# First layer normalisation in finer steps: gate products interleaved with gate sums, a second square-sum product for the root, scaled quarters handed over one by one

## Chip, cores, metric

One Trainium2 chip, all 8 cores, one program on each; every core works on one of the eight images. The time is the device time of the slowest core in microseconds (us), the median of several runs.

## What is computed

Two layers in a row on x of shape (8, 64, 64, 16), float32. The change lies at the seam between them, in the last step of the first layer and the first step of the second:

```python
# layer 0, end: two gates per pixel and channel
w = sigmoid(conv1x1(relu(conv1x1(context))))
alpha_tan, alpha_norm = split(w, 2)
x = (alpha_tan + alpha_norm) * x
# layer 1, start: normalise over the 16 channels, then a 2-D Fourier transform
mu  = mean(x, -1);  var = mean((x - mu)**2, -1)
h   = pw((x - mu) * rsqrt(var + 1e-3) * g1 + b1, w_te, b_te)
F   = fft2(h)          # mixed per frequency, gelu, inverse transform, residual
# then a second normalisation, a depthwise 3x3, gelu, a projection, residual
```

The oriented pooling of layer 0, and everything behind the transform, is not touched.

## The kernel before

The program is written engine by engine: each engine's function lists its instructions in the order in which they run, and engines wait for each other on named semaphores. Nothing is planned by a scheduler, so the order in the code is the order on the chip.

An image lies with 128 partitions (64 rows y, twice: channels 0 to 7 and 8 to 15) and 512 elements in each (64 columns x, 8 channels). The tensors of the seam are `tg` (tanh of the gates, two per element), `sq` (a scratch tile, first for the gate sum and later for the squares), `x2` (the product with the image), `xc` (x2 less its mean), `st` (rows of 64 per-pixel statistics), and `zq` (the normalised image, laid out as four quarters of two channels each, each channel's 64 columns side by side). In the profile, `xc`, `sq` and `zq` carry the name kept, `tg` carries prod, and `x2` carries x, because they are views of larger tiles.

The seam runs in this order, line numbers in brackets:

- ScalarE takes tanh of the gates in two halves of 32 columns [604].
- VectorE adds the two gates of each half [788], then multiplies each half by the image [791], then sums each half over its 8 channels into st row 0 [794].
- TensorE multiplies st row 0 by the constant `half_mean` (`channel_sums`), which adds the two partition halves and spreads the mean, into part of bank 2.
- VectorE subtracts the mean by halves [805], ScalarE squares by halves [612], VectorE sums the squares by halves [810], TensorE multiplies that sum by `half_mean` (`square_sums`) into another part of bank 2.
- VectorE adds epsilon into st row 3 [813], ScalarE takes the reciprocal root of row 3 into row 4 [615], and VectorE refines it by one Newton step in three instructions [816, 817, 818].
- VectorE multiplies `xc` by the root, two quarters of `zq` at a time [820], and TensorE starts the transform along y (the `Y_ps` loop), which waits for `zq_made` ahead of each quarter `cq`.

The same Python function `norm(i, ...)` on VectorE and on ScalarE also writes the second normalisation (i = 1), further down.

On TensorE, `keep_clock(n)` issues n products of zeros into an unused bank, so that the engine is not idle while it waits. `KEEP_NORM[0]` holds three counts: ahead of the channel sums, ahead of the square sums, and ahead of the Y loop. A float32 product of this kernel shows as two loads of weights (PEld) and two MATMUL rows (PE) in the trace, called passes here; `keep_clock(8)` is 16 passes.

GpSimd (POOL) sets several tiles to zero at the start and, at the seam, adds a bias to x2 for the residual of layer 1 [516]. Nearly all of TensorE's instructions carry line 860, that of the helper `mm`.

Of the kernel before, what the change touches and what calls it, by code (L numbers as in the profile page):

```python
# [9 lines left out]
ACT = mybir.ActivationFunctionType  # L10
# [3 lines left out]
H, W, C = 64, 64, 16  # L14
HID, KR, GATE = 32, 8, 32
P = 128
# [19 lines left out]
EPS = 1e-3  # L36
# [20 lines left out]

PIECES = [(6, 0, 8, 0), (7, 0, 4, 1), (4, 4, 4, 1)]
KEEP_Z = 5
KEEP_START, KEEP_TURN, KEEP_NEAR, KEEP_PART, KEEP_NORM = 10, 4, 1, (2, 1), ((8, 6, 8), (4, 2, 6))  # L60

CHANNEL_OF = [CH * h + 2 * q + c for q in range(4) for h in range(2) for c in range(2)]

# [183 lines left out]
def oriented_mixer(nc, win_in, img_in, zeros_in, edges_in, front_in, place_in, turn_in, late_in, masks_in, spec_in, out,  # L247
                   front_at, place_at, turn_at, late_at, masks_at, spec_at):
    with ExitStack() as ctx:
        def sb(name, *shape):  # L250
            return ctx.enter_context(nc.sbuf_tensor(name, list(shape), F32))
# [3 lines left out]
        def S(name):  # L255
            if name not in sems:
                sems[name] = ctx.enter_context(nc.semaphore(name))
            return sems[name]
# [5 lines left out]
        def K(name):  # L264
            for at, tile in ((front_at, front_sb), (place_at, place_sb), (turn_at, turn_sb), (late_at, late_sb), (masks_at, masks_sb), (spec_at, spec_sb)):
                if name in at:
                    r, c, n = at[name]
                    return tile[0:r, c:c + n]
            raise KeyError(name)
# [31 lines left out]
        x2 = sb("x2", P, W, CH)  # L301
        st = sb("st", P, 8, W)
# [13 lines left out]
        zq = spare[:, 1536:2048].rearrange("p (q c x) -> p q c x", q=4, c=2)  # L316
# [4 lines left out]
        hb1, dcrow = sb("hb1", HID, P), sb("dcrow", P, P)  # L321
        feg, cw = sb("feg", P, HID), sb("cw", P, 3, PX, HID)
        hb2, edge_w = sb("hb2", P, HID), sb("edge_w", P, PX, HID)
        touch, clock_zeros = sb("touch", P, 1), sb("clock_zeros", P, P)

        bank = [ctx.enter_context(nc.psum_tensor(f"bank{i}", [P, BANK], F32)) for i in range(8)]
        acc, red, gate_ps = bank[0], bank[2], [bank[6], bank[1]]
# [14 lines left out]
        far_ps = {1: taps_of(3, 0, 4), 2: taps_of(1, 0, 3), 3: taps_of(3, 0, 2), 4: taps_of(3, 4, 1)}  # L342
        rT_ps = [bank[2], bank[5]]
        ln_ps = [[red[:, 256 + 128 * i + 64 * j:256 + 128 * i + 64 * j + 64] for j in range(2)] for i in range(2)]

        Y_ps, F_ps, FT_ps = [[bank[0], bank[1]], [bank[7], bank[3]]], [[bank[5], bank[6]], [bank[7], bank[3]]], [[bank[0], bank[1]], [bank[5], bank[6]]]
        G_ps, Z_ps, P_ps = [[bank[4], bank[7]], [bank[0], bank[1]]], [bank[5], bank[6]], [[bank[3], bank[4]], [bank[7], bank[1]]]
# [74 lines left out]
        def _(pl):  # L422
# [7 lines left out]


            pl.memset(projp[:, :, :], 0.0).then_inc(S("projp_clear"), 1)
            pl.memset(z2[:, :, :], 0.0).then_inc(S("tail_clear"), 1)
            pl.memset(zT[:, :, :], 0.0).then_inc(S("tail_clear"), 1)
            pl.memset(dcrow[:, :], 0.0).then_inc(S("dcrow_clear"), 1)
# [78 lines left out]
            bias = lambda name: K(name).unsqueeze(1).to_broadcast([P, W, CH])  # L514
# [4 lines left out]
        def _(act):  # L519
# [86 lines left out]
            def norm(i):  # L606

                act.activation(touch[:, :], clock_zeros[:, 0:1], ACT.Abs_reciprocal_sqrt, bias=1.0)
                for h in range(2):
                    half = slice(32 * h, 32 * h + 32)  # L610
                    act.wait_ge(S(f"ln{i}_centred"), h + 1)
                    act.activation(sq[:, half, :], xc[:, half, :], ACT.Square).then_inc(S(f"ln{i}_squared"), 1)

                act.wait_ge(S(f"ln{i}_var"), 1)
                act.activation(st[:, 4, :], st[:, 3, :], ACT.Abs_reciprocal_sqrt).then_inc(S(f"ln{i}_root"), 1)  # L615
                act.activation(touch[:, :], clock_zeros[:, 0:1], ACT.Gelu)

            norm(0)

            results(act, copy, 0, "Y", Y_out)  # L620
# [7 lines left out]
            for ri in range(2):  # L628
                Z_out(copy, 1, 1, ri).then_inc(S("Z_sb1"), 1)
            results(act, copy, 0, "P", P_out)  # L630
            norm(1)
            act.wait_ge(S("tail_clear"), 2)
            for b in range(2):
# [10 lines left out]
        def _(v):  # L644
            step_n = 0

            def step(ins):
                nonlocal step_n
                ins.then_inc(S("dve_step"), 1)
                step_n += 1  # L650
                v.wait_ge(S("dve_step"), step_n)
# [103 lines left out]
            for s in PRODUCTS:  # L755
                a, b = TILES[s]
# [27 lines left out]
            halves = [slice(32 * h, 32 * h + 32) for h in range(2)]  # L784
            v.wait_ge(S("img_loaded"), 16)
            for h, half in enumerate(halves):
                v.wait_ge(S("tg_sb"), h + 1)
                v.scalar_tensor_tensor(out=sq[:, half, :], in0=tg[:, half, 0, :], scalar=2.0, in1=tg[:, half, 1, :], op0=ALU.add, op1=ALU.add).then_inc(S("tg_summed"), 1)
            for h, half in enumerate(halves):
                v.wait_ge(S("tg_summed"), h + 1)  # L790
                v.scalar_tensor_tensor(out=x2[:, half, :], in0=sq[:, half, :], scalar=0.5, in1=img[:, half, :], op0=ALU.mult, op1=ALU.mult).then_inc(S("x2_made"), 1)  # L791
            for h, half in enumerate(halves):
# [6 lines left out]
            def norm(i, have, dst, src, wide, done):  # L799


                v.wait_ge(S(f"ln{i}_ps"), 1)
                for h in range(2):
                    half = slice(32 * h, 32 * h + 32)
                    v.scalar_tensor_tensor(out=xc[:, half, :], in0=across(ln_ps[i][0][:, half]), scalar=-1.0, in1=have[:, half, :],
                                           op0=ALU.mult, op1=ALU.add).then_inc(S(f"ln{i}_centred"), 1)
                for h in range(2):
                    half = slice(32 * h, 32 * h + 32)
                    v.wait_ge(S(f"ln{i}_squared"), h + 1)
                    v.tensor_reduce(st[:, 2, half], sq[:, half, :], AX_X, ALU.add).then_inc(S(f"ln{i}_square_sum"), 1)  # L810
                v.wait_ge(S(f"ln{i}_ps"), 2)
                ve, y0, a, b, y = (st[:, n, :] for n in range(3, 8))
                v.tensor_scalar(ve, ln_ps[i][1], EPS, None, ALU.add).then_inc(S(f"ln{i}_var"), 1)  # L813

                v.wait_ge(S(f"ln{i}_root"), 1)
                step(v.tensor_tensor(a, y0, y0, ALU.mult))  # L816
                step(v.scalar_tensor_tensor(out=b, in0=a, scalar=-0.5, in1=ve, op0=ALU.mult, op1=ALU.mult))  # L817
                step(v.scalar_tensor_tensor(out=y, in0=b, scalar=1.5, in1=y0, op0=ALU.add, op1=ALU.mult))  # L818
                for d, xs in dst:
                    v.tensor_tensor(d, src(xs), wide(y, xs), ALU.mult).then_inc(S(done), 1)  # L820


            norm(0, x2, [(zq[:, a:a + 2].rearrange("p q c x -> p q x c"), slice(a, a + 2)) for a in (0, 2)],
                 lambda qs: xc[:, :, :].rearrange("p x (q c) -> p q x c", c=2)[:, qs],
                 lambda y, qs: y.unsqueeze(1).unsqueeze(3).to_broadcast([P, 2, W, 2]), "zq_made")

            copy = v.tensor_copy
            results(v, copy, 1, "Y", Y_out)
# [10 lines left out]
            for q in range(2):  # L839
# [5 lines left out]
            v.wait_ge(S("tail_clear"), 2)  # L845

            norm(1, x1, [(z2[:, 1 + a:1 + b, :], slice(a, b)) for a, b in ((0, W // 2 + 1), (W // 2 + 1, W))], lambda xs: xc[:, xs, :],
                 lambda y, xs: across(y[:, xs]), "z2_made")
            for b in range(2):
# [9 lines left out]
        def _(pe):  # L859
            mm = lambda o, l, rhs, start=True, stop=True: pe.matmul(o, l, rhs, start=start, stop=stop, skip_group_check=True)  # L860

            def keep_clock(n, unused=bank[1]):

                for _ in range(n):
                    mm(unused[:, 0:P], clock_zeros[:, :], clock_zeros[:, :])
# [158 lines left out]
            def square_sums(i):  # L1024
                keep_clock(KEEP_NORM[i][1], bank[(5, 1)[i]])
                pe.wait_ge(S(f"ln{i}_square_sum"), 2)
                mm(ln_ps[i][1], K("half_mean"), st[:, 2, :]).then_inc(S(f"ln{i}_ps"), 1)

            pe.wait_ge(S("spec_loaded"), 16)
            channel_sums(0, 1)  # L1030
            square_sums(0)

            keep_clock(KEEP_NORM[0][2], bank[5])
            half_rows = lambda h: slice(64 * h, 64 * h + 64)
            for cq in range(4):
                pe.wait_ge(S("zq_made"), cq // 2 + 1)
                for c in range(2):
                    for ri in range(2):
                        ins = mm(Y_ps[cq // 2][cq % 2][half_rows(ri), P * c:P * c + P], zq[:, cq, c, :], K("dft_y")[:, P * ri:P * ri + P])
                if cq % 2:  # L1040
                    ins.then_inc(S("Y_ps"), 1)
# [58 lines left out]
            for w in range(NW):  # L1100
                for h in range(2):
                    rows, at = slice(64 * h, 64 * h + 64), 64 * (w // 8) + 32 * h
                    own = f_late if w >= 12 else f_ps
                    mm(own[at:at + 32, 64 * (w % 8):64 * (w % 8) + 64], x1[rows, PX * w:PX * w + PX, :].rearrange("p x c -> p (x c)"), K("ident")[rows, rows], w % 8 == 0 or w == 12, False)
            square_sums(1)

            keep_clock(KEEP_NORM[1][2])
# [51 lines left out]
```

## Time and profile before

| | |
|---|---|
| median of 3 runs | 90.91 us (90.85 to 91.09) |
| the profiled execution | 90.93 us |
| span of its slowest core, core 2 | 89.1 us (all cores: 87.9 to 89.1) |
| busy share of PE / DVE / ACT / POOL | 92% / 53% / 42% / 33% |
| share of the chain that ended last: PE / DVE / ACT | 83% / 8% / 3% |
| granted TensorE clock, mean of core 2 | 1.000 |

The span runs from the first to the last instruction of a core; the remaining 1.8 us of the time lie around it. A busy TensorE is not the same as a TensorE at work: the products of zeros count as busy. So the share of the chain by engine says less than the chain in order of time, which lists step by step what released what. PE means TensorE's matrix products, PEld its loads of weights, DVE is VectorE, ACT is ScalarE.

### The profile page before, as it was taken

The numbers are of one execution on the slowest core, as the hardware profiler recorded it, in microseconds if no ns is written. First come the engines' busy times: TensorE is split into PE (matmuls) and PEld (weight loads), VectorE is DVE, ScalarE is ACT, GpSimd is POOL, SyncE is SP. The second block draws the span as 40 slices with busy tenths as digits, with TensorE's granted clock in tenths as the row PEclk, the third lists the DMA queues.
The fourth block names the chain that finished last, engine by engine and source line by source line (L and its number), as shares of the span: only waits on it lengthen the run. The fifth ranks groups of instructions, "written<-read, shape, count | busy, mean of one in ns | idle before, by whom it ended". The sixth has DMA issues, their size and how long they took to land.

```text
span 89.1 us, 2118 instructions; the slowest of 8 cores (87.9 to 89.1 us)
## 1 busy us (share of the span) xinstructions
PE 81.7 (92%) x882; PEld 55.4 (62%) x882; DVE 47.5 (53%) x120; ACT 37.4 (42%) x78; POOL 29.2 (33%) x52
## 2 busy tenths in 40 slices
PE   5998999999999999999997899879999999899950
PEld 5964975535545423336766799744999898845410
DVE  0000686999999999950118664640282864530320
ACT  4102238495899005010348362647432735523130
POOL 7400089979982989338302300000000000000000
PEclk9999999999999999999999999999999999999999
DMA  1989700220000000000000000000000000000022
GB/s 29 245 211 277 244 26 6 40 56 0 0 4 7 0 0 7 0 0 7 0 0 0 0 0 7 0 0 0 7 0 0 0 7 0 0 7 0 0 59 59
DMA packets 2286, 2.91 MB, mean 33 GB/s; under 512 B 1168, under 2 KB 1424, under 8 KB 2276
## 3 DMA queue, kind: packets, MB, share of 16 engines
q1 hardware_dynamic: 2132, 2.68, 11.9%
q8 instruction: 7, 0.11, 0.5%
q10 hardware_dynamic: 144, 0.09, 0.4%
q14 instruction: 3, 0.02, 0.1%
HBM read 2.49 MB, written 0.28 MB: 31 GB/s over the span
## 4 chain that ended last, share of the span: by engine, by line
PE 83%; DVE 8%; ACT 3%; issue 2%; ACTq 0%
PE bank L860 82%; DVE st L810 1%; DVE x L791 1%; DVE st L794 1%; PE bank L1055 1%; DVE kept L820 1%; ACT prod L604 1%; ACT prod L520 1%; ACT st L615 1%; ACT hid L528 1%; DVE st L816 1%; DVE st L817 1%; DVE st L818 1%; DVE st L813 1%; ACT prod L641 1%
## 5 line engine op out<-in xcount | busy, mean ns | idle before, releaser
L860 PE MATMUL bank<-clock_zeros 128*128 128x128 f32 x114 | 17.8, 310 | 1.0 <-DVE clock_zeros L653 1.0
L860 PEld LDWEIGHTS bank<-clock_zeros 128*128 128x128 f32 x114 | 15.7, 216 | 2.5 <-issue 1.2
L860 PE MATMUL bank<-near_diff,turn_c 64*64 64x512 f32 x60 | 16.6, 594 | 0.0
L860 PE MATMUL bank<-near_sum,turn_c 64*64 64x512 f32 x60 | 16.6, 594 | 0.0
L860 PEld LDWEIGHTS bank<-near_sum,turn_c 64*64 64x64 f32 x60 | 6.4, 132 | 6.5 <-issue 4.8
L860 PE MATMUL bank<-prod,place_c 128*64 128x512 f32 x40 | 9.2, 600 | 0.0
L767 DVE TENSOR_TENSOR prod<-kept,bank 128x512 f32<-128x512 f32 x12 | 7.8, 678 | 0.0
L520 ACT ACTIVATE prod<-bank 128x256 f32<-128x256 f32 (+1 forms) x10 | 4.3, 428 | 7.8 <-PE bank L860 6.9
L860 PE MATMUL bank<-near_sum,place_c 64*64 64x512 f32 x16 | 7.4, 602 | 0.1
L520 ACT ACTIVATE kept<-bank 128x512 f32<-128x512 f32 x12 | 6.8, 594 | 1.4 <-PE bank L860 1.4
L860 PE MATMUL bank<-projp,turn_c 64*64 64x512 f32 x16 | 7.3, 605 | 0.0
L860 PE MATMUL bank<-spec_c,prod 128*64 128x64 f32 (+1 forms) x224 | 7.1, 222 | 0.2 <-DVE prod L368 0.2
L860 PEld LDWEIGHTS bank<-spec_c,prod 128*64 128x64 f32 (+1 forms) x224 | 6.6, 129 | 0.4 <-ACT prod L520 0.3
L860 PEld LDWEIGHTS bank<-near_diff,turn_c 64*64 64x64 f32 x60 | 6.5, 132 | 0.0
L860 PE MATMUL bank<-zT,cw 112*128 112x256 f32 (+1 forms) x18 | 5.7, 459 | 0.1
L860 PEld LDWEIGHTS bank<-prod,place_c 128*64 128x64 f32 x40 | 2.6, 136 | 4.9 <-issue 4.0
L860 PEld LDWEIGHTS bank<-zT,cw 112*128 112x128 f32 x18 | 3.2, 189 | 2.6 <-issue 2.4
L379 DVE COPY prod<-bank 64x256 f32<-64x256 f32 x6 | 2.5, 420 | 4.3 <-PE bank L860 4.2
L860 PEld LDWEIGHTS bank<-late_w,prod 128*128 128x128 f32 x32 | 3.6, 192 | 0.8 <-ACT prod L626 0.8
L767 DVE TENSOR_TENSOR prod<-bank,weights 128x512 f32<-128x512 f32 x6 | 4.1, 682 | 0.0
L444 POOL TENSOR_TENSOR near_sum<-projp 128x512 f32<-128x512 f32 x1 | 1.3, 1262 | 8.3 <-ACT projp L520 8.3
L441 POOL TENSOR_TENSOR near_diff<-projp 128x512 f32<-128x512 f32 x3 | 3.8, 1275 | 0.0
(166 smaller groups left out, 134.3 us busy)
## 6 DMA issues: line engine op xcount, KB each, us to landing
late_w<-in_late SPq DMA_DIRECT2D x1, 720.0 KB, 6.9
spec_c<-in_spec SPq DMA_DIRECT2D x1, 416.0 KB, 6.7
win<-in_win SPq DMA_DIRECT2D x2, 198.0 KB, 3.4
turn_c<-in_turn SPq DMA_DIRECT2D x1, 256.0 KB, 5.5
img<-in_img SPq DMA_DIRECT2D x1, 256.0 KB, 6.2
out<-prod SPq DMA_DIRECT2D x2, 128.0 KB, 2.3
border<-border_scratch SPq DMA_DIRECT2D x2, 72.0 KB, 2.8
front_w<-in_front ACTq DMA_DIRECT2D x1, 89.0 KB, 3.5
```

The costliest lines, as they stand in the source:

```text
L379: return copy(dst, Z_ps[q][64 * kxh:64 * kxh + 64, :].rearrange("p (n r c i) -> p n r c i", n=8, r=2, i=2)[:, :, ri])
L441: pl.tensor_tensor(near_diff[:, n - 1, :], shifted(n), shifted(-n), ALU.subtract).then_inc(S("far_added"), 1)
L444: pl.tensor_tensor(near_sum[:, 0, :], shifted(1), shifted(-1), ALU.add).then_inc(S("next_added"), 1)
L520: copy = lambda dst, src, **kw: act.activation(dst, src, ACT.Copy, **kw)
L528: act.activation(hid[:, :, :].rearrange("p j y -> p (j y)"), conv_ps, ACT.Relu, bias=K("b3")).then_inc(S("hid_sb"), 1)
L604: act.activation(tg[:, 32 * h:32 * h + 32, :, :].rearrange("p x s c -> p (x s c)"), gate_ps[h][:, :], ACT.Tanh, scale=0.5).then_inc(S("tg_ ...
L615: act.activation(st[:, 4, :], st[:, 3, :], ACT.Abs_reciprocal_sqrt).then_inc(S(f"ln{i}_root"), 1)
L641: act.activation(yout[64:P, 256:512], f_late[64:P, 256:512], ACT.Identity, bias=K("b_fp")[64:P, :]).then_inc(S("y_sb1"), 1)
L767: v.tensor_tensor(pixels(prod[:, 1 + s, :]), pixels(turned), by_channel(weight), ALU.mult).then_inc(S("prod_made"), 1)
L791: v.scalar_tensor_tensor(out=x2[:, half, :], in0=sq[:, half, :], scalar=0.5, in1=img[:, half, :], op0=ALU.mult, op1=ALU.mult).then_inc(S(" ...
L794: ins = v.tensor_reduce(st[:, 0, half], x2[:, half, :], AX_X, ALU.add)
L860: mm = lambda o, l, rhs, start=True, stop=True: pe.matmul(o, l, rhs, start=start, stop=stop, skip_group_check=True)
```

## The change

Four edits, all around the first normalisation.

1. VectorE: the gate sum and the product of a half now stand in one loop. The order was sum 0, sum 1, product 0, product 1; it is now sum 0, product 0, sum 1, product 1.
2. The square sum is multiplied by `half_mean` twice: first into a new place `root_ps` in bank 6, then, as before, into bank 2. ScalarE takes the reciprocal root straight from `root_ps`, with epsilon as the activation's bias (a new tile `eps`, set by POOL at the start). VectorE still adds epsilon to its own copy for the Newton step, and now waits for that addition before the Newton step begins.
3. `zq` is made in three pieces: quarter 0, quarter 1, quarters 2 and 3 together. The Y loop waits for one piece more at each of its first three quarters.
4. The products of zeros ahead of the Y loop go from 8 to 6.

```diff
-KEEP_START, KEEP_TURN, KEEP_NEAR, KEEP_PART, KEEP_NORM = 10, 4, 1, (2, 1), ((8, 6, 8), (4, 2, 6))
+KEEP_START, KEEP_TURN, KEEP_NEAR, KEEP_PART, KEEP_NORM = 10, 4, 1, (2, 1), ((8, 6, 6), (4, 2, 6))
...
+        root_ps = bank[6][:, 0:64]
...
             pl.memset(projp[:, :, :], 0.0).then_inc(S("projp_clear"), 1)
+            pl.memset(eps[:, :], EPS).then_inc(S("eps_made"), 1)
...
-                act.wait_ge(S(f"ln{i}_var"), 1)
-                act.activation(st[:, 4, :], st[:, 3, :], ACT.Abs_reciprocal_sqrt).then_inc(S(f"ln{i}_root"), 1)
+                if i == 0:
+                    act.wait_ge(S("eps_made"), 1)
+                    act.wait_ge(S("root_ps"), 1)
+                    act.activation(st[:, 4, :], root_ps, ACT.Abs_reciprocal_sqrt, bias=eps[:, :]).then_inc(S("ln0_root"), 1)
+                else:
+                    act.wait_ge(S("ln1_var"), 1)
+                    act.activation(st[:, 4, :], st[:, 3, :], ACT.Abs_reciprocal_sqrt).then_inc(S("ln1_root"), 1)
...
                 v.scalar_tensor_tensor(out=sq[:, half, :], ...).then_inc(S("tg_summed"), 1)
-            for h, half in enumerate(halves):
                 v.wait_ge(S("tg_summed"), h + 1)
                 v.scalar_tensor_tensor(out=x2[:, half, :], ...).then_inc(S("x2_made"), 1)
...
                 v.tensor_scalar(ve, ln_ps[i][1], EPS, None, ALU.add).then_inc(S(f"ln{i}_var"), 1)
+                v.wait_ge(S(f"ln{i}_var"), 1)
                 v.wait_ge(S(f"ln{i}_root"), 1)
                 step(v.tensor_tensor(a, y0, y0, ALU.mult))
...
-            norm(0, x2, [(zq[:, a:a + 2].rearrange("p q c x -> p q x c"), slice(a, a + 2)) for a in (0, 2)],
+            norm(0, x2, [(zq[:, a:b].rearrange("p q c x -> p q x c"), slice(a, b)) for a, b in ((0, 1), (1, 2), (2, 4))],
...
                 pe.wait_ge(S(f"ln{i}_square_sum"), 2)
+                if i == 0:
+                    mm(root_ps, K("half_mean"), st[:, 2, :]).then_inc(S("root_ps"), 1)
                 mm(ln_ps[i][1], K("half_mean"), st[:, 2, :]).then_inc(S(f"ln{i}_ps"), 1)
...
             for cq in range(4):
-                pe.wait_ge(S("zq_made"), cq // 2 + 1)
+                pe.wait_ge(S("zq_made"), min(cq, 2) + 1)
```

## Rows read from the trace of the kernel before

**Rows 1.** Cores: span and mean granted TensorE clock, of the slowest core.

```profile
core 2: 89.1 us, clock 1.000
```

**Rows 2.** Chain that ended last, at the seam: start us, duration us, what.

```profile
46.60 0.61 ACT prod L604
...
47.23 0.42 DVE kept L788
...
48.32 0.67 DVE st L794 x2
...
51.69 0.24 DVE st L813
...
51.95 0.27 ACT st L615
...
52.24 0.24 DVE st L816
...
53.02 0.62 DVE kept L820
...
53.69 3.86 PE bank L860 x96
```

**Rows 3.** Timeline, gate sums, products and channel sums: start us, us, engine, line.

```profile
46.44 0.42 DVE L788 SCALAR_TENSOR_TENSOR kept<-prod 128x256 f32<-128x256 f32 x1 [2.02 <-ACT prod L604]
47.57 0.42 DVE L791 SCALAR_TENSOR_TENSOR x<-kept,img 128x256 f32<-128x256 f32 x1
47.91 0.42 DVE L791 SCALAR_TENSOR_TENSOR x<-kept,img 128x256 f32<-128x256 f32 x1
48.24 0.41 DVE L794 TENSOR_REDUCE st<-x 128x32 f32<-128x256 f32 x1
```

**Rows 4.** Timeline of TensorE, square-sum product, products of zeros, and a later back-to-back pair.

```profile
46.48 2.05 PE L860 MATMUL bank<-clock_zeros 128*128 128x128 f32 x16
...
51.22 0.43 PE L860 MATMUL bank<-st,spec_c 128*128 128x64 f32 x2 [0.36 <-DVE st L810]
51.49 2.00 PE L860 MATMUL bank<-clock_zeros 128*128 128x128 f32 x16
...
71.15 0.56 PE L860 MATMUL bank<-st,spec_c 128*128 128x64 f32 x4
```

**Rows 5.** Timeline, POOL: its first wait for another engine, and its addition at the seam.

```profile
11.57 1.26 POOL L444 TENSOR_TENSOR near_sum<-projp 128x512 f32<-128x512 f32 x1 [8.27 <-ACT projp L520]
...
48.40 1.32 POOL L516 TENSOR_TENSOR kept<-x,late_w 128x512 f32<-128x512 f32 x1 [5.29 <-DVE x L791]
```

**Rows 6.** Timeline of ScalarE, load of the root's function table.

```profile
47.22 1.28 ACT L608 ACT_TABLE_LOAD   x1
```

**Rows 7.** One line's instructions: an activation of 128x64 from PSUM with a bias.

```profile
L531 ACT ACTIVATE th<-bank,half_b x1: 313/313/313, 9.2 to 9.2; 128x64 f32<-128x64 f32 x1
```

**Rows 8.** Timeline, the scaling into quarters, and a copy with a like layout.

```profile
53.02 0.61 DVE L820 TENSOR_TENSOR kept<-kept,st 128x256 f32<-128x256 f32 x1
53.47 0.62 DVE L820 TENSOR_TENSOR kept<-kept,st 128x256 f32<-128x256 f32 x1
57.57 0.58 DVE L362 COPY prod<-bank 128x256 f32<-128x256 f32 x1 [0.34 <-PE bank L860]
```

**Rows 9.** One line's instructions, by length: min/median/max ns, first and last start.

```profile
L816 DVE TENSOR_TENSOR st<-st x2: 226/226/227, 52.2 to 74.8; 128x64 f32<-128x64 f32 x2
L820 DVE TENSOR_TENSOR z<-kept,st x2: 408/420/433, 75.6 to 76.0; 128x264 f32<-128x264 f32 x1, 128x248 f32<-128x248 f32 x1
```

**Rows 10.** Timeline, the Y loop.

```profile
53.69 1.97 PE L860 MATMUL bank<-spec_c,kept 128*64 128x128 f32 x32 [0.19 <-DVE kept L820]
```

**Rows 11.** Stretches of core 5: us, PE, PEld, DVE, ACT, POOL busy, granted clock.

```profile
46.00:50.00 4.00, 3.15 (x27) 2.76 (x25) 3.24 (x9) 2.20 (x4) 1.33 (x1) 1.00 0.00 0
50.00:54.00 4.00, 3.81 (x46) 3.62 (x48) 2.39 (x7) 2.13 (x4) 0.00 (x0) 1.00 0.02 4
```

**Rows 12.** Timeline, the first products of zeros of the kernel.

```profile
1.04 4.63 PE L860 MATMUL bank<-clock_zeros 128*128 128x128 f32 x20 [1.04 <-DVE clock_zeros L653]
```

More of the change, by code:

```diff
@@ L323, in oriented_mixer @@
         hb2, edge_w = sb("hb2", P, HID), sb("edge_w", P, PX, HID)
-        touch, clock_zeros = sb("touch", P, 1), sb("clock_zeros", P, P)
+        touch, clock_zeros, eps = sb("touch", P, 1), sb("clock_zeros", P, P), sb("eps", P, 1)
         bank = [ctx.enter_context(nc.psum_tensor(f"bank{i}", [P, BANK], F32)) for i in range(8)]
@@ L820, in norm @@
                     v.tensor_tensor(d, src(xs), wide(y, xs), ALU.mult).then_inc(S(done), 1)
-            norm(0, x2, [(zq[:, a:a + 2].rearrange("p q c x -> p q x c"), slice(a, a + 2)) for a in (0, 2)],
+            norm(0, x2, [(zq[:, a:b].rearrange("p q c x -> p q x c"), slice(a, b)) for a, b in ((0, 1), (1, 2), (2, 4))],
                  lambda qs: xc[:, :, :].rearrange("p x (q c) -> p q x c", c=2)[:, qs],
-                 lambda y, qs: y.unsqueeze(1).unsqueeze(3).to_broadcast([P, 2, W, 2]), "zq_made")
+                 lambda y, qs: y.unsqueeze(1).unsqueeze(3).to_broadcast([P, qs.stop - qs.start, W, 2]), "zq_made")
             copy = v.tensor_copy
```

## The prediction

> **What bounds the kernel now.** I read the cores first: the slowest spans 89.1 us at a mean granted clock of 1.000 [rows 1], and the profiled execution took 90.93 us, so 1.8 us lie outside the span and are taken as fixed. The median of the three runs is 90.91 us; the sum made against 90.93 needs no correction worth naming. Then the chain of waits in order of time. The page puts 83% of it on TensorE, but at the seam it alternates: ScalarE's second tanh ends at 47.21, and from there to the Y loop at 53.69 the chain runs through one small VectorE or ScalarE instruction after another [rows 2], each starting 0.02 to 0.05 us after the one before. TensorE works on products of zeros in that time. So these 6.5 us are a latency, and every link shortened there moves the Y loop. From 53.69 the chain is TensorE's or directly fed by it to the end; nothing in it comes from POOL or a DMA, so an earlier Y loop should move everything behind it by the same amount.
>
> **Part 1, product right behind its sum.** Sum 0 ends at 46.86, then VectorE stands idle until the tanh releases sum 1 at 47.23; product 0 comes only after that, at 47.57, product 1 at 47.91, the first reduction at 48.24 [rows 2, 3]. Two instructions that wait for nothing follow each other at a pitch of 0.34 us though each lasts 0.42 [rows 3]. After the change product 0 starts at about 46.88, in the idle time. Sum 1 can follow from 46.88 + 0.34 = 47.22, which is no later than the tanh lets it, so it stays at 47.23 and ends at 47.65. Product 1 now waits for that end and starts at 47.67 instead of 47.91: 0.24 us gained. The reductions follow at 48.00 and 48.34, and the second ends at 48.75 instead of 48.99. What could hide this gain: TensorE's 16 passes of zeros ahead of the channel sums, which are through at 48.53 [rows 4], 0.22 us before the new end, so they cover nothing. POOL's addition waits for both products and starts 0.24 us earlier too; it moves along the reductions, which it already ran beside [rows 5]: the pair took 0.67 us from 48.32, no more than 0.34 of pitch for the first [rows 2, 3], so I cost that at nothing. ScalarE's table load for the root starts at 47.22 and lasts 1.28 [rows 6]; the squares, its next real work, come over a microsecond later and do not meet it. The lower end of this part: if sum 1 could start only when product 0 has ended (46.88 + 0.42 + 0.02 = 47.32), 0.09 less, 0.15. I take 0.24, because the rows show the overlap.
>
> **Part 2, root from a second product.** Before: the product's result is there at 51.67, VectorE adds epsilon 51.69 to 51.93, ScalarE's root 51.95 to 52.22, Newton from 52.24 [rows 2, 4]. After: TensorE makes `root_ps` first, so ScalarE starts at 51.69. The nearest row for an activation of this size from PSUM with a bias of its own is 0.31 us [rows 7], so the root is there at 52.00 and would allow Newton at 52.02, 0.22 earlier. But VectorE's own addition now waits for the second product, and the added wait puts Newton behind that addition. The second product's price has no row of its own. Low end: four passes in a row take 0.56 against 0.43 for two, 0.13. High end: the next product after this one starts 0.27 behind it (51.22 to 51.49) [rows 4]. Two passes of the stream of zeros, 2 x 2.00 / 16, are 0.25 with the tail of the last pass in it. I take 0.22, close to the high end because that is the same place. The addition then runs from 51.91 to 52.15 and Newton starts at 52.17: a gain of 0.07 (0.16 at the low end, 0.02 at the high one). The farthest bound is a second product that takes as long as a lone one, 0.43: Newton at 52.38, a loss of 0.14. So most of what is taken off the path here comes back as the wait for the second product; what is next late is VectorE's addition, not ScalarE's root. Queued behind the new wait on VectorE is only the Newton step, which needed the addition anyway; in the second normalisation the same wait stands ahead of a later one and costs nothing. The eps tile is one more small fill at the head of POOL, which waits 8.27 us for ScalarE after its fills [rows 5]; nothing feels it. No DMA is moved, and SP's queue is as it was.
>
> **Part 3, quarters one by one.** The two halves of `zq` took 0.61 and 0.62 us, starting 0.45 apart, and TensorE's Y loop started 0.05 after the first was done [rows 2, 8]. A piece of half the length has no row. VectorE's contiguous instructions give 0.226 us for 64 elements and 0.42 for about 256, that is 1.01 ns an element [rows 9]; the strided scaling takes 0.2 us more for 256, and so does a copy that also scatters its result, 0.58 [rows 8]. If the surcharge is per instruction, 128 elements take 0.62 - 128 x 1.01 ns = 0.49 (gain 0.13); if it goes with the elements, the slope is 0.45/256 = 1.76 ns and they take 0.39 (gain 0.23); strictly half would be 0.31 (gain 0.31). I take 0.41, a gain of 0.21, because the pitch of 0.45 itself is 0.11 longer than that of contiguous work, so the surcharge sits in the stream. The later pieces must not come late. The Y loop's 32 passes take 1.97 [rows 10], so it wants quarter 1 about 0.49 after quarter 0 and quarter 2 about 0.98 after. With pitches of 0.25, quarter 1 is done 0.25 and quarters 2 and 3 about 0.71 after quarter 0; both are hidden behind TensorE, with 0.24 and 0.27 to spare. The third instruction, some 0.08 us of VectorE, is hidden by the same cover.
>
> On that slope a page can be weighed against the row. The Trainium skill, Vector Engine (DVE) Microarchitecture Reference, section Measured stream behaviour on trn2, says that a destination which hops with every element streams at 1.71 ns a column instead of 1.05; by the first the piece would take 0.40 us and the sum be 0.53, by the second 0.48 and 0.45. The pitch above leans to the first.
>
> **Part 4, 6 products of zeros instead of 8.** The first pass of zeros comes at 51.49 + 0.22 (second product) - 0.24 (part 1) = 51.47. At 0.125 a pass [rows 4], 12 passes are through at 52.97; the Y loop is now wanted at 53.69 - 0.52 = 53.17. So they do not bind, by 0.20. Sixteen would have ended at 53.47 and given back 0.30. By itself this part is worth nothing; it is the cover of parts 2 and 3.
>
> **Sum.** 0.24 + 0.07 + 0.21 = 0.52 us off the span: 90.93 - 0.52 = 90.41 us. The bounds of the parts (0.15 to 0.24, 0.02 to 0.16, 0.13 to 0.31) give 0.30 to 0.71, that is 90.22 to 90.63.
>
> **The rivals.**
>
> *Fixed costs win.* Sum 1 waits until product 0 has ended and the short piece pays the whole surcharge: 0.15 + 0.07 + 0.13 = 0.35, 90.58 us. For it: none of the shortened instructions has a row. Against it: the overlaps at 47.57 and 47.91 [rows 3]. The Trainium skill, VectorE: DVE Perf Modes, section The DRAIN you can't avoid, has the next instruction held until the pipe is empty, which is this case for sum 1; these two rows disagree, since the second starts before the first has ended.
>
> *The second product is free.* If it ends early enough that the root is the last to come, part 2 is worth 0.22 and the sum 0.67: 90.26 us. The back-to-back passes in 0.56 speak a little for it, the 0.27 at the very place against.
>
> *The second product is dear.* It costs as much as a lone one, part 2 loses 0.14, and the fixed costs come on top: 0.15 - 0.14 + 0.13 = 0.14, 90.79 us, which is no change that can be told. Against it: TensorE streams without gaps everywhere else.
>
> *The clock falls (slower).* TensorE is kept awake at the seam by zeros, and the change takes 4 passes out and puts 2 in. If the granted clock fell to the lower of its two levels (1.2 of 2.4 GHz) around 51 us, the zeros would go at the pace of the kernel's very first ones, 20 passes in 4.63, 0.23 each [rows 12] (I take that as the slow pace, an estimate): 12 passes end at 51.47 + 2.78 = 54.25 instead of letting the Y loop in at 53.17, and the loop itself takes twice 1.97. That is 1.08 + 1.97, 93.5 us; it decides as soon as a stretch between 49 and 58 us shows less than 1.00. Against it: core 5 had TensorE busy for only 3.15 of the 4 us from 46 to 50, and the granted clock stayed at 1.00 there and in the next 4 us [rows 11]; the change also shortens the idle time ahead of the channel sums and leaves that ahead of the Y loop at about 0.2.
>
> **How the numbers follow.** Forecast 0.58, fixed costs 0.16, free product 0.07, dear product 0.13, clock 0.06. A measurement of this kernel tells about 0.3% (0.27 us) from no change. Faster by more than that: the first three, 0.81. Within it: 0.13. Slower: 0.06. The range takes in the first three with the bounds of the parts, and the dear product's 90.79: 90.15 to 90.80 us. The likeliest time is 90.41.
>
> **What would show it.** Part 1: product 0 at 46.9, product 1 at 47.7, the reductions through 0.24 earlier against the tanh. Part 2: ScalarE's root 0.02 behind the first product and over before VectorE's addition ends; Newton released by VectorE, not by ScalarE. Part 3: a first piece of about 0.41, the Y loop without a gap between its quarters. Part 4: TensorE idle for 0.1 to 0.3 us ahead of the Y loop, and the rest of the chain unchanged in length. It would be wrong if sum 1 comes after 47.3, if the zeros run up to the Y loop, if the Y loop stalls for quarter 1, or if any granted clock falls.

## Result and profile after

The changed kernel takes 90.44 us (median) against 90.88 us for the kernel before in the same series; the ratio is 0.995, 95% interval 0.993 to 0.9969. That is 0.45 us faster (0.005 x 90.88). The forecast was 90.41. In some executions one core shows a lower clock and the time is some per cent longer; the ratios leave these out (the medians do not), and no line shown is from such a core.

The slowest core of the profiled execution:

```profile
core 1: 88.9 us, clock 1.000
```

Its span is only 0.2 us shorter than that of before [rows 1]: in this execution the second tanh ends at 47.37 (timeline of ScalarE, next fence) instead of 47.21 [rows 2], and ahead of the tanh the change adds only POOL's fill of the eps tile. So the change has to be read from the tanh on.

```profile
46.77 0.60 ACT L607 ACTIVATE prod<-bank 128x512 f32<-128x512 f32 x1 [0.27 <-PE bank L868]
```

The chain of waits of the changed kernel at the seam, core 1: start us, duration us, what.

```profile
46.61 0.43 DVE kept L796
...
47.07 0.42 DVE x L798
47.49 0.35 DVE kept L796
...
47.86 0.42 DVE x L798
48.29 0.67 DVE st L801 x2
...
51.18 0.67 PE bank L868 x4
...
51.88 0.23 DVE st L820
...
52.14 0.23 DVE st L824
...
52.92 0.39 DVE kept L828
...
53.35 3.86 PE bank L868 x96
```

From the second tanh's end to the Y loop it is 53.35 - 47.37 = 5.98 us; before it was 53.69 - 47.21 = 6.48 [rows 2]. VectorE's own timeline has the start of sum 1, which the chain gives only from the end of product 0 on:

```profile
47.41 0.42 DVE L796 SCALAR_TENSOR_TENSOR kept<-prod 128x256 f32<-128x256 f32 x1
```

All eight cores show 5.98 or 5.99 here and 6.48 or 6.49 before. This length, called the seam below, repeats to 0.02 us from core to core and from run to run, so it tells apart what the times (uncertain by 0.2 to 0.4%) can't. Three things are to be seen in the chain: product 0 (47.07) now stands between the two sums; ScalarE's root has left the chain, and VectorE's own addition [L820] stands where the root stood; the first piece of the scaling [L828] takes 0.39 where the first half took 0.62.

The root itself, in the timeline of ScalarE, and the products in that of TensorE:

```profile
51.72 0.31 ACT L620 ACTIVATE st<-bank,eps 128x64 f32<-128x64 f32 x1 [1.04 <-PE bank L868]
```

```profile
51.18 0.66 PE L868 MATMUL bank<-st,spec_c 128*128 128x64 f32 x4 [0.36 <-DVE st L817]
51.68 1.56 PE L868 MATMUL bank<-clock_zeros 128*128 128x128 f32 x12
53.35 1.97 PE L868 MATMUL bank<-spec_c,kept 128*64 128x128 f32 x32
```

Two square-sum products take 0.66 where one took 0.43 [rows 4]: the second costs 0.23. The 12 passes of zeros end at 53.24, 0.11 ahead of the Y loop. The loop's 32 passes take 1.97, as before [rows 10]: no gap between the quarters. The granted clock stayed at 1.00 (a stretch of core 1, columns as in rows 11):

```profile
50.00:54.00 4.00, 3.52 (x36) 3.14 (x36) 2.95 (x10) 2.47 (x5) 0.00 (x0) 1.00 0.01 2
```

One thing was not foreseen, and lies 20 us further down. The second normalisation, which the change should not touch in time, got longer. Its chain in the kernel before, and then in the changed kernel:

```profile
74.53 0.27 ACT st L615
...
74.82 0.24 DVE st L816
```

```profile
74.20 0.27 ACT st L623
74.47 0.03 issue
74.49 0.02 DVEq L823
74.51 0.04 issue
74.56 0.23 DVE st L824
```

From the start of the root to the Newton step it is 0.36 us instead of 0.29; on all eight cores the Newton step starts 0.09 to 0.10 after the root's end instead of 0.02 to 0.03. DVEq is VectorE's sequencer: the wait for the root has become a step of its own there, because the change put a second wait (for the addition) in front of the same instruction. From the Y loop to that root it is 20.85 us in both kernels, within 0.01. So the balance is 6.48 - 5.98 = 0.50 us gained at the seam and 0.07 given back, 0.43 in all, against 0.45 by the ratio.

### The profile page after: what moved, and what is told of

Same layout as the page of the kernel before. It is cut to its first block, busy times and chain, and to the rows that moved or that the text cites. A ratio compares the mean times of both kernels' runs of the same rounds, so it can differ in the third digit from the quotient of the medians.

```text
span 88.9 us, 2119 instructions; the slowest of 8 cores (87.6 to 88.9 us)
## 1 busy us (share of the span) xinstructions
PE 81.5 (92%) x880; PEld 55.3 (62%) x880; DVE 47.6 (54%) x121; ACT 37.5 (42%) x78; POOL 29.2 (33%) x53
## 4 chain that ended last, share of the span: by engine, by line
PE 77%; DVE 8%; DMA 5%; ACT 3%; issue 2%; SPq 0%; DVEq 0%; ACTq 0%
PE bank L868 77%; DMA win<-in_win 5%; DVE x L798 1%; DVE kept L796 1%; DVE st L817 1%; DVE st L801 1%; PE bank L1065 1%; ACT prod L607 1%; ACT prod L523 1%; ACT hid L531 1%; DVE st L826 1%; DVE st L825 1%; DVE st L820 1%; ACT prod L649 1%; DVE st L824 1%
## 5 line engine op out<-in xcount | busy, mean ns | idle before, releaser
L868 PEld LDWEIGHTS bank<-clock_zeros 128*128 128x128 f32 x110 | 15.2, 217 | 2.5 <-issue 1.2
```

## Experiments

Three theories stood at the start. **Links**: every link of the seam counts by its own length, 0.21 (part 1) + 0.06 (part 2) + 0.23 (part 3), with the zeros as a bound that must stay out of the way. **Root**: taking the addition out of ScalarE's way is what gains, the rest is hidden. **Zeros**: the 8 products of zeros were in the way, and cutting them to 6 is the gain. All times are against the kernel before, in the same series.

### One part alone

**Part 1 alone.**

```diff
-            for h, half in enumerate(halves):
                 v.wait_ge(S("tg_summed"), h + 1)
                 v.scalar_tensor_tensor(out=x2[:, half, :], ...
```

> The kernel before with the products interleaved with the gate sums, and nothing else. Theory (every link of the seam counts by its own length): second product 0.45 us after the start of sum 1 instead of 0.68, second reduction over 1.56 us after the second tanh instead of 1.78, Y loop 6.26 us after it instead of 6.48; the time falls by 0.2 us, about 90.7. Rival (the whole gain is the root's shortcut, the rest hidden): seam still 6.48, no change.

Measured: ratio 0.9975 (0.9955 to 0.9996), 90.68 us. The second tanh ends at 46.82 + 0.60 = 47.42 and the chain then shows

```profile
47.91 0.42 DVE x L790
48.34 0.67 DVE st L793 x2
...
53.71 3.86 PE bank L859 x96
```

so the reductions are through 1.59 after the tanh by this view, and the seam is 6.29. Part 1 is worth 0.2, as Links has it; Root falls.

**Part 2 alone**, with 8 products of zeros and halves of zq as before.

```diff
+        root_ps = bank[6][:, 0:64]
...
+            pl.memset(eps[:, :], EPS).then_inc(S("eps_made"), 1)
...
+                    act.wait_ge(S("eps_made"), 1)
+                    act.wait_ge(S("root_ps"), 1)
+                    act.activation(st[:, 4, :], root_ps, ACT.Abs_reciprocal_sqrt, bias=eps[:, :]).then_inc(S("ln0_root"), 1)
...
+                v.wait_ge(S(f"ln{i}_var"), 1)
...
+                if i == 0:
+                    mm(root_ps, K("half_mean"), st[:, 2, :]).then_inc(S("root_ps"), 1)
```

> The kernel before with the second square-sum product, the root from it and the added wait; halves of zq and 8 products of zeros as before. Theory: Newton begins 0.96 us after the product starts instead of 1.02, released by VectorE's own addition, but the zeros now begin 0.23 us later and end about 53.72 against a wanted 53.63, so the Y loop starts no earlier: seam 6.45 to 6.55 us, no change of time. Rival (the root's shortcut carries the gain): seam shorter by 0.2 us or more, about 90.65.

Measured: ratio 1.0 (0.9981 to 1.0019), 90.98 us; seam 6.45 us. TensorE's timeline shows who holds the Y loop (the view ends inside the loop, so its last line counts only some of the 32 passes):

```profile
51.46 2.00 PE L869 MATMUL bank<-clock_zeros 128*128 128x128 f32 x16
53.39 0.88 PE L869 MATMUL bank<-spec_c,kept 128*64 128x128 f32 x12
```

The loop starts before the modelled end of the zeros (53.46): it waits for TensorE, not for VectorE. Of part 2's 0.06 the zeros leave 0.03, and the second normalisation takes 0.07. Part 2 by itself gains nothing.

**Part 3 alone**, with 8 products of zeros.

```diff
-            norm(0, x2, [(zq[:, a:a + 2]..., slice(a, a + 2)) for a in (0, 2)],
+            norm(0, x2, [(zq[:, a:b]..., slice(a, b)) for a, b in ((0, 1), (1, 2), (2, 4))],
...
-                pe.wait_ge(S("zq_made"), cq // 2 + 1)
+                pe.wait_ge(S("zq_made"), min(cq, 2) + 1)
```

> The kernel before with zq in three pieces and the Y loop's finer waits; 8 products of zeros as before. Theory: first piece 0.39 us instead of 0.61, Y loop 0.22 us earlier, just as the zeros end (53.49): seam 6.24 to 6.30 us, time lower by 0.2, about 90.7. Rival (the 8 zeros bind at once): seam 6.40 or more, gain under 0.1.

Measured: ratio 0.9958 (0.9929 to 0.9988), 90.71 us; seam 6.26. The zeros end where the loop starts, and just do not bind: a loop that they hold starts 0.07 ahead of their modelled end (the run before this one, 53.39 against 53.46), here it is 0.03 (53.13 against 51.16 + 2.00), and 0.05 after the end of the first piece (52.69 + 0.39), as in the kernel before:

```profile
51.16 2.00 PE L860 MATMUL bank<-clock_zeros 128*128 128x128 f32 x16
53.13 1.09 PE L860 MATMUL bank<-spec_c,kept 128*64 128x128 f32 x16
```

**Part 4 alone.**

```diff
-KEEP_START, ..., KEEP_NORM = ..., ((8, 6, 8), (4, 2, 6))
+KEEP_START, ..., KEEP_NORM = ..., ((8, 6, 6), (4, 2, 6))
```

> The kernel before with 6 instead of 8 products of zeros ahead of the Y loop, nothing else. Theory: TensorE idles 0.7 us ahead of the Y loop instead of 0.2, seam 6.48 us as before, no change of time. Rival (the zeros were in the way all along, and cutting them is the gain): seam shorter by 0.2 to 0.5, 90.4 to 90.7.

Measured: ratio 1.0 (0.9984 to 1.0015); seam 6.48. TensorE (core 3) simply idles longer ahead of the loop, 0.63 us instead of 0.19 [rows 10 have the loop of before]:

```profile
51.46 1.56 PE L860 MATMUL bank<-clock_zeros 128*128 128x128 f32 x12
53.65 1.97 PE L860 MATMUL bank<-spec_c,kept 128*64 128x128 f32 x32 [0.63 <-DVE kept L820]
```

Zeros falls as a cause.

**The whole change with 8 products of zeros** (part 4 undone).

> The changed kernel with 8 products of zeros ahead of the Y loop again. Theory: the 16 passes begin 0.50 us behind the square-sum product and last 2.00, so they end 0.33 behind the point where the Y loop started in the changed kernel; a loop that is held has started up to 0.07 before that modelled end. Seam (second tanh to Y loop) 6.24 to 6.31 us instead of 5.98, time about 90.7. Rival (parts 1 to 3 alone carry the gain): seam 5.98, time 90.44.

Measured: ratio 0.9983 (0.9954 to 1.0011), 90.70 us; seam 6.24. The 16 passes stand in the way:

```profile
51.22 2.00 PE L868 MATMUL bank<-clock_zeros 128*128 128x128 f32 x16
53.15 1.97 PE L868 MATMUL bank<-spec_c,kept 128*64 128x128 f32 x32
```

So part 4 is worth nothing alone (ratio 1.0) and 6.24 - 5.98 = 0.26 us as the cover of the others.

### What part 2 gives back

**The two products in the other order**, VectorE's first.

```diff
-                if i == 0:
-                    mm(root_ps, K("half_mean"), st[:, 2, :]).then_inc(S("root_ps"), 1)
                 mm(ln_ps[i][1], K("half_mean"), st[:, 2, :]).then_inc(S(f"ln{i}_ps"), 1)
+                if i == 0:
+                    mm(root_ps, K("half_mean"), st[:, 2, :]).then_inc(S("root_ps"), 1)
```

> The changed kernel with the two square-sum products in the other order: VectorE's copy first, ScalarE's second. Theory (the second product costs 0.22 to 0.23 wherever it stands): ScalarE's root starts 0.23 later, lasts 0.31 and releases Newton: 1.01 to 1.04 us from product to Newton instead of 0.96, all of part 2 gone, seam 6.04 to 6.06, time 0.06 higher. Rival (the second product is nearly free, and Newton waits for something else, such as the added wait): 0.80 to 0.90 from product to Newton, seam under 5.95.

Measured: ratio 0.9976 (0.9954 to 0.9999), 90.64 us; seam 6.20, and 1.17 us from the product to Newton. That is slower than either theory had it. The chain says why (core 2):

```profile
51.09 0.67 PE bank L868 x4
...
51.78 0.02 ACTq L619
...
51.85 0.32 ACT st L620
...
52.20 0.02 DVEq L823
...
52.26 0.24 DVE st L824
```

ScalarE's root and VectorE's Newton step each start 0.09 after the end of what releases them (51.76 to 51.85, 52.17 to 52.26), through a step of their sequencers (ACTq, DVEq), where the chain of before has 0.02 at both places. Both instructions have two waits in front of them in the changed kernel, and here the one listed second (L619, L823) comes last.

**The added wait moved down one instruction.**

```diff
                 v.tensor_scalar(ve, ln_ps[i][1], EPS, None, ALU.add).then_inc(S(f"ln{i}_var"), 1)
-                v.wait_ge(S(f"ln{i}_var"), 1)
                 v.wait_ge(S(f"ln{i}_root"), 1)
                 step(v.tensor_tensor(a, y0, y0, ALU.mult))
+                v.wait_ge(S(f"ln{i}_var"), 1)
```

> The changed kernel with the added wait moved one instruction down, behind the Newton step's first instruction, which needs the root alone. Theory: that first instruction starts when ScalarE's root is there, 0.85 to 0.88 us after the product instead of 0.96, and the second instruction is no longer held by the addition: seam 5.88 to 5.91 instead of 5.98, time 90.35. Rival (VectorE runs strictly one after the other): Newton as before at 0.96, seam 5.98.

Measured: ratio 0.9917 (0.9891 to 0.9943), 90.16 us, from four runs; seam 5.91, Newton 0.88 after the product. The first Newton instruction is released by the root and overlaps the addition:

```profile
51.63 0.23 DVE L820 TENSOR_SCALAR st<-bank 128x64 f32<-128x64 f32 x1 [0.75 <-PE bank L867]
51.82 0.23 DVE L822 TENSOR_TENSOR st<-st 128x64 f32<-128x64 f32 x1
```

The second normalisation is back at its old length, with no sequencer step:

```profile
73.88 0.27 ACT st L623
...
74.16 0.24 DVE st L822
```

That shows that the added wait was what lengthened the second normalisation.

**One product, no addition.** ScalarE takes the root of twice the variance from bank 2, VectorE adds epsilon inside the Newton step; the factor of minus the root of 2 that is left over goes into the constants of the transform.

```diff
-                    mm(root_ps, K("half_mean"), st[:, 2, :]).then_inc(S("root_ps"), 1)
...
+    t["dft_y"] = -np.sqrt(2.0) * m.reshape(P, -1)
...
+            pl.memset(eps[:, :], 2 * EPS).then_inc(S("eps_made"), 1)
...
+                    act.wait_ge(S("ln0_ps"), 2)
+                    act.activation(st[:, 4, :], ln_ps[0][1], ACT.Abs_reciprocal_sqrt, bias=eps[:, :], scale=2.0)...
...
+                    v.wait_ge(S("ln0_root"), 1)
+                    step(v.tensor_tensor(a, y0, y0, ALU.mult))
+                    step(v.scalar_tensor_tensor(out=b, in0=ln_ps[0][1], scalar=EPS, in1=a, op0=ALU.add, op1=ALU.mult))
+                    step(v.scalar_tensor_tensor(out=y, in0=b, scalar=-1.5, in1=y0, op0=ALU.add, op1=ALU.mult))
```

> The changed kernel with the second product and VectorE's addition taken out: ScalarE takes the root of twice the variance from bank 2, and the Newton step adds epsilon to the same product in its second instruction (the factors left over go into the transform's constants). Theory: Newton starts 0.85 to 0.88 us after the product, as with the moved wait, and the zeros begin 0.23 earlier: seam 5.88 to 5.91, time 90.35. Rival (the second bank is what lets ScalarE and VectorE work on it quickly; a shared one costs): seam 5.98 or more.

Measured: ratio 0.9934 (0.9907 to 0.9962), 90.41 us; seam 5.98, Newton 0.95 after the product. The second product was not needed for the changed kernel's seam, but the 0.07 to 0.10 that were expected on top did not come. The seam is what the rival of this run had (a bank that ScalarE and VectorE share costs); against it, the two waits again stand in the chain, and the next run keeps the shared bank:

```profile
52.16 0.02 ACTq L619
...
52.22 0.32 ACT st L620
...
52.57 0.02 DVEq L821
...
52.64 0.24 DVE st L822
```

**The same with single waits** (the diff is against the kernel with one product). ScalarE's wait for the eps tile goes ahead of its table load, VectorE's wait for the product goes, since the root comes after it.

```diff
+                if i == 0:
+                    act.wait_ge(S("eps_made"), 1)
                 act.activation(touch[:, :], clock_zeros[:, 0:1], ACT.Abs_reciprocal_sqrt, bias=1.0)
...
-                    act.wait_ge(S("eps_made"), 1)
                     act.wait_ge(S("ln0_ps"), 2)
...
-                v.wait_ge(S(f"ln{i}_ps"), 2)
+                if i == 1:
+                    v.wait_ge(S("ln1_ps"), 2)
```

> The kernel with one square-sum product, with two waits moved: ScalarE's wait for the eps tile goes ahead of the root's table load, and VectorE's wait for the product in front of the Newton step goes (the root, which it also waits for, comes after that product). Theory formed from the last runs (an instruction with a second wait in front of it starts 0.07 to 0.08 later when the second wait is the late one): root 0.47 us after the product instead of 0.53, Newton 0.80 to 0.82 instead of 0.95, seam 5.82 to 5.85 instead of 5.98. Rival (the lag is that of an activation from PSUM with a bias tile, and of VectorE's start after idling): Newton as before at 0.95, seam 5.98.

Measured: seam 5.85, Newton 0.82 after the product; ratio 0.9948 (0.9907 to 0.9989), too wide to tell 0.13 us. The sequencer steps are gone from this part of the chain:

```profile
50.86 0.45 PE bank L874 x2
51.31 0.02 issue
51.33 0.32 ACT st L621
51.66 0.02 issue
51.68 0.24 DVE st L824
```

No work was taken out between the two, only waits moved, and the seam is shorter by 0.13: the theory formed from the two misses holds, and the rivals (a lag of PSUM, of the bias, of an idle engine, of a shared bank) fall.

### The first piece, cut again

```diff
-            norm(0, x2, [(zq[:, a:b]..., slice(a, b)) for a, b in ((0, 1), (1, 2), (2, 4))],
+            norm(0, x2, [(zq.rearrange("p q c x -> p x (q c)")[:, :, a:b], slice(a, b)) for a, b in ((0, 1), (1, 2), (2, 4), (4, 8))],
...
-                pe.wait_ge(S("zq_made"), min(cq, 2) + 1)
                 for c in range(2):
+                    pe.wait_ge(S("zq_made"), (c + 1, 3, 4, 4)[cq])
```

> The changed kernel with quarter 0 cut once more: channel 0, channel 1, quarter 1, quarters 2 and 3; the Y loop waits for each. Theory (the surcharge of the scaling goes with the elements, 1.76 ns each): first piece 0.27 to 0.28 us instead of 0.39, Y loop 0.12 earlier, seam 5.86, TensorE not stalled inside the loop, time 90.3. Rival (surcharge per instruction): first piece 0.42, seam 6.0.

Measured: ratio 0.994 (0.9918 to 0.9962), 90.43 us; seam 5.87. One line's instructions in the changed kernel, then in this one (core 2):

```profile
L828 DVE TENSOR_TENSOR kept<-kept,st x3: 383/384/619, 52.9 to 53.4; 128x128 f32<-128x128 f32 x2, 128x256 f32<-128x256 f32 x1
```

```profile
L828 DVE TENSOR_TENSOR kept<-kept,st x4: 256/322/615, 52.3 to 52.9; 128x64 f32<-128x64 f32 x2, 128x128 f32<-128x128 f32 x1, 128x256 f32<-128x256 f32 x1
```

and this one's Y loop in the timeline of TensorE:

```profile
52.67 2.02 PE L868 MATMUL bank<-spec_c,kept 128*64 128x128 f32 x32
```

The first piece, channel 0, takes 0.27 (channel 1 has the 0.256 of the view). From 128 to 256 elements, 0.384 to 0.619 us, it is 1.84 ns an element, with about 0.15 fixed; the line through both gives 0.27 for 64, as measured. So the surcharge of the strided scaling goes with the elements. Whether it is the source's or the result's is not shown: a single channel writes side by side and only its source steps, and it lies on the same line. The seam is 0.11 shorter, but inside the Y loop 0.05 is lost (2.02 instead of 1.97), which the expectation had excluded: with one instruction more, quarter 1 is ready only at 53.09 and its weights load from 53.14 on, so a pair of its passes takes 0.31 instead of 0.27. Some 0.06 are left.

### All of it together

One product, single waits, channel 0 first, and the wait for the image moved up VectorE's list.

> One product, single waits, channel 0 first, and the wait for the image moved up in VectorE's list. Theory: the gains add: 5.98 - 0.15 - 0.12 - 0.02 = 5.69 us from the second tanh to the Y loop, zeros no hindrance (they end 0.05 before), time 0.3 below the changed kernel, about 90.15. Rival (something else becomes late, such as the zeros or the later pieces): seam 5.78 or more, or a gap inside the Y loop.

Measured: ratio 0.993 (0.9903 to 0.9957), 90.32 us; seam 5.73 against an expected 5.69 (the parts gave 0.13, 0.11 and next to nothing, expected 0.15, 0.12 and 0.02), with the Y loop at 2.02 to 2.03. The changed kernel beside it in the same series:

> The changed kernel itself, beside the three others on the same chip: seam 5.98, 0.5% faster than the kernel before.

Measured: ratio 0.9954 (0.9926 to 0.9982), 90.48 us; seam 5.98. The combined version is faster than the kernel before; by the traces it is 0.25 shorter than the changed kernel at the seam, 0.07 shorter in the second normalisation and 0.05 longer in the Y loop, but the two intervals overlap, and the times alone do not tell them apart. Moving the image's wait brought the first gate sum forward, from 0.09 after the first tanh (46.52 to 46.61 in the changed kernel) to 0.02 (core 2, 46.45 to 46.47), but gave nothing on the path: the reductions end 1.57 to 1.59 after the second tanh in both.

## The prediction, step by step

**Part 1**, forecast 0.24, measured 0.20 to 0.21. The mechanism was as forecast: product 0 in the idle time, sum 1 right behind the tanh, product 1 at 47.86. Each step lags a few hundredths more than forecast: sum 1 begins 0.04 after the tanh's end instead of 0.02 (at 47.41, the pitch of 0.34 behind product 0), product 1 0.45 after sum 1 instead of 0.44, and the reductions end 1.09 after product 1 begins instead of 1.08. The rival with fixed costs (sum 1 after the end of product 0) did not come: sum 1 starts at 47.41, product 0 runs from 47.07 to 47.49.

**Part 2**, forecast 0.07, measured 0.06 (51.18 to 52.14 against 51.22 to 52.24). The second product was sized at 0.22 and took 0.23. That VectorE's addition and not the root is last was right in the whole change; the order swapped, and the wait moved, show it from both sides. The root itself was sized too early: it starts 0.54 after the product, forecast 0.47, because its two waits cost a sequencer step. In the changed kernel the addition hides that; in three of the experiments it decided.

**The step that failed** is the sentence that in the second normalisation the same wait "stands ahead of a later one and costs nothing". It costs 0.07 us. It was reasoned from the order of the events alone: the addition is long done when the root arrives. But the wait for the root is no longer attached to the Newton instruction; it is a step of the sequencer ahead of it, and that step is the late one. The Trainium skill, Perfetto Trace Analysis, section Identifying Dependency Chains, says that an instruction which waits on several engines may have extra wait instructions put in front of it. The trace agrees (DVEq L823 at 74.49) and adds the price, 0.07. That price could have been read ahead of the change. In the kernel before, ScalarE's first layer has two waits in front of it, and starts 0.09 after TensorE's end at 7.88, through the same kind of step (chain, core 2):

```profile
7.88 0.02 issue
7.90 0.02 ACTq L527
...
7.97 0.48 ACT hid L528
```

**Part 3**, forecast 0.21, measured 0.22 (alone) to 0.24 (from the scaling's start to the Y loop, 0.67 before and 0.43 after). The piece took 0.39, forecast 0.41, bounds 0.31 to 0.49; the bound with the surcharge in the elements, 0.39, was the one that holds. The Trainium skill, Vector Engine (DVE) Microarchitecture Reference, section Measured stream behaviour on trn2, gives 1.71 ns a column for a destination that hops 4 KiB with every element. Here the hop is 64 elements of 4 bytes and the slope was 1.84, so the direction agrees and the measurement decides the size. The later pieces were hidden, as forecast.

**Part 4**, forecast as no bound by 0.20, measured 0.11 to spare by the modelled end of the zeros. The forecast took 0.125 a pass and no tail for the last one: 12 passes take 1.56, not 1.50. With 8 products it was to give back 0.30 and gave back 0.26, since a held loop starts 0.07 ahead of that end.

**The sum**: 0.20 + 0.06 + 0.24 = 0.50 at the seam, against 0.52, less 0.07 in the second normalisation: 0.43. The clock rival did not come (1.00 from 46 to 58 us). The range and the sign held, with one small cost overlooked and the gains sized a little off in both directions. That 90.44 lies only 0.03 from 90.41 is in part luck: the forecast was 0.52 off 90.93, the measurement 0.45 off 90.88, and the lower start makes up for most of the cost that was overlooked.

## What to carry to other kernels

In a chain of short instructions, look at how many waits stand directly in front of each one: in these runs a single wait cost 0.02, a second one 0.07 more when it came last, so the wait that arrives last is the one that should be alone. Put waits that are long satisfied ahead of an earlier instruction of the same engine, or drop those that another wait implies. When a helper is shared by two places, price every edit at both; and before a step is moved off the path by doubling its input, ask whether the copy itself becomes the next thing to wait for.

## What was not expected of the hardware

A second wait in front of an instruction costs 0.07 us when the late event is the one waited for by the sequencer: 0.09 from release to start instead of 0.02, on VectorE and on ScalarE alike. The chain shows it as a piece named DVEq or ACTq of 0.02, with 0.02 to 0.03 of issue before and 0.04 to 0.05 behind it. It stands at the root and at the Newton steps, at ScalarE's first layer, and at the first gate sum, which waits for the image and the tanh, and it is gone wherever a single wait was left: at the root and the seam's Newton step with single waits, in the second normalisation with the added wait moved, at the first gate sum in the combined kernel.

The line of the step is each time that of the wait listed second. Where the wait listed first came last, nothing was lost: at the changed kernel's seam the addition ends at 52.11 and Newton starts at 52.14, though it also waits for the root. Whether listing the late wait first would do as well as having it alone was not run.
